# Expert rank inputs on column halves, a weight piece outside its ring, and a gate activation in two halves

## What was changed

It has three parts.

1. Down's rank inputs: the weight tile of one expert, 128x64, was padded with zeros to 128x128, and the two experts of a pair added into the same 128 PSUM rows. Now it is 128x64, and the first expert writes PSUM rows 0 to 63, the second rows 64 to 127, in turn. The matmuls stay 44 for a pair of experts, 512 columns each.
2. The last piece of the output projection (chunk 3, piece 3) has a place of its own (HOMEW) and is loaded before the pieces of chunk 1. It was in the ring's slot that chunk 2's last piece holds.
3. The experts' gate tile is activated in two instructions of 512 columns, each with a `ready` and a `free` of its own. Where the set was last a gate's, the next tile starts when the first half is free, and waits for the second ahead of its second matmul.

```diff
-                a = np.zeros((KB_I, 128, 128), np.float32)
-                a[:, :, h * 64:h * 64 + 64] = gf(ins, "L0_ffn_down_qa", f).reshape(64, II).T.reshape(
-                    KB_I, 128, 64)
-                return a.transpose(1, 0, 2).reshape(128, KB_I * 128)
-            P.append((("dqa", p, h), 128, KB_I * 128, dqa))
+                a = gf(ins, "L0_ffn_down_qa", f).reshape(64, II).T.reshape(KB_I, 128, 64)
+                return a.transpose(1, 0, 2).reshape(128, KB_I * 64)
+            P.append((("dqa", p, h), 128, KB_I * 64, dqa))
...
-                s.take(("g", f, m))
+                s.take(("g", f, m), 2, 2)
...
+        HOME_W = at("HOMEW", 2560, BF16, O_XB + 24576)
...
+        def wait_half(e, key):
+            e.wait_ge(free[S.of[key][0]], S.of[key][2] - 1)
...
             for c in range(NC_):
-                for i in range(4):
-                    load(("wo", c, i), ("wo", c, i) if i < 3 else
-                         ("wo", c, 3) if c < NC_ - 1 else ("wo3", NT - 1))
+                if c == 1:
+                    e.wait_ge(lr_ready, KB_H)
+                    load(("wo", NC_ - 1, 3))
+                for i in range(4 if c < NC_ - 1 else 3):
+                    load(("wo", c, i), ("wo", c, i) if i < 3 else ("wo", c, 3))
...
                     for n0 in halves:
+                        if second and k == 0 and n0:
+                            wait_set(e, key)
...
                     for h in (0, 1):
                         wait_piece(e, ("dqa", p, h))
-                        buf, o, _ = where["dqa", p, h]
-                        for k in range(KB_I):
-                            e.wait_ge(gu_ready, gu_nth(2 * p + h, k))
-                            for n0 in (0, HALF):
-                                mm = e.matmul(PS[s][:, n0:n0 + HALF], buf[:, o + k * 128:o + k * 128 + 128],
+                    for k in range(KB_I):
+                        e.wait_ge(gu_ready, gu_nth(2 * p + 1, k))
+                        for n0 in (0, HALF):
+                            for h in (0, 1):
+                                buf, o, _ = where["dqa", p, h]
+                                mm = e.matmul(PS[s][h * 64:h * 64 + 64, n0:n0 + HALF],
+                                              buf[:, o + k * 64:o + k * 64 + 64],
                                               gu_(2 * p + h, k)[:, n0:n0 + HALF],
-                                              start=(h == 0 and k == 0), stop=(h == 1 and k == KB_I - 1))
+                                              start=(k == 0), stop=(k == KB_I - 1))
...
+                            before = S.prev[key]
+                            if before[0] == "g" and before[1] != "s":
+                                wait_half(e, key)
+                                wait_piece(e, key)
+                                tile(key, key, KB_D, xe, end=False, second=True)
...
-                                if n0:
+                                if n0 or w == "g":
                                     mm.then_inc(ready[s], 1)
...
-                    e.activation(gu_(f, m), ps(key)[:, 0:T], AF.Silu).then_inc(free[S.of[key][0]], 1)
+                    s, n = S.of[key][0:2]
+                    e.wait_ge(ready[s], n - 1)
+                    e.activation(gu_(f, m)[:, 0:HALF], PS[s][:, 0:HALF], AF.Silu).then_inc(free[s], 1)
+                    e.wait_ge(ready[s], n)
+                    e.activation(gu_(f, m)[:, HALF:T], PS[s][:, HALF:T], AF.Silu).then_inc(free[s], 1)
```

More of the change, by code:

```diff
@@ L159, in __init__, with take @@
         self.of = {}
-    def take(self, key, readers=1):
+        self.last = [None] * 4
+        self.prev = {}
+    def take(self, key, readers=1, parts=1):
         s = self.n % 4
@@ L164, in take @@
         before = self.free_n[s]
-        self.ready_n[s] += 1
+        self.prev[key] = self.last[s]
+        self.last[s] = key
+        self.ready_n[s] += parts
         self.free_n[s] += readers
@@ L343, in build_kernel @@
         homex_in = [sem("homex_in%d" % i) for i in range(4)]
+        homew_in = sem("homew_in")
         x0_in = [sem("x0_in%d" % i) for i in range(8)]
@@ L413, in build_kernel @@
                     landed[key] = (homel_in[key[2]], 16)
+                elif key == ("wo", NC_ - 1, 3):
+                    where[key] = (HOME_W, 0, None)
+                    landed[key] = (homew_in, 16)
                 else:
@@ L610, in eng_tensor, with tile @@
         def eng_tensor(e):
-            def tile(key, wkey, kb, rhs, start=0, stop=None, halves=(0, HALF), end=True, per_k=None):
+            def tile(key, wkey, kb, rhs, start=0, stop=None, halves=(0, HALF), end=True, per_k=None,
+                     second=False):
                 s = S.of[key][0]
@@ L885, in eng_tensor @@
                             key = (w, f, m)
-                            wait_set(e, key)
-                            wait_piece(e, key)
-                            tile(key, key, KB_D, xe, end=False)
+                            before = S.prev[key]
[3 more added lines that the diff above has]
+                                tile(key, key, KB_D, xe, end=False, second=True)
+                            else:
+                                wait_set(e, key)
+                                wait_piece(e, key)
+                                tile(key, key, KB_D, xe, end=False)
                         if m == 0:
@@ L1018, in eng_scalar @@
                     key = ("g", f, m)
-                    wait_ready(e, key)
-                    e.activation(gu_(f, m), ps(key)[:, 0:T], AF.Silu).then_inc(free[S.of[key][0]], 1)
+                    s, n = S.of[key][0:2]
[3 more added lines that the diff above has]
+                    e.activation(gu_(f, m)[:, HALF:T], PS[s][:, HALF:T], AF.Silu).then_inc(free[s], 1)
             for t in range(NT):
```

## What the kernel has to compute

```python
def _fused_linear(x, W, qa, qb, scale, w):
    out = x @ W.T
    a = jnp.einsum('th,krh->tkr', x, qa)          # 8 x 8 = 64 rank inputs
    b = jnp.einsum('tkr,khr->tkh', a, qb)
    mix = jnp.einsum('tkh,tk->th', b, w)
    return out + scale[None, :] * mix
...
    xe = x + w @ muW.T                            # the mask, 2048 wide
    gate = jax.nn.silu(_fused_linear(xe, gW, gqa, gqb, gs, w))
    up = _fused_linear(xe, uW, uqa, uqb, us, w)
    return _fused_linear(gate * up, dW, dqa, dqb, ds, w)   # I = 1408, H = 2048
...
return jnp.einsum('bsh,ho->bso', left * right, Wo) + bo    # 2560 -> 2048
```

## The kernel as it stood

| what | value |
| --- | --- |
| time, median of 3 runs (range) | 3881.72 us (3881.5 to 3882.38) |
| the profiled execution: its time, its span | 3917.71 us, 3916.2 us |
| spans of the cores | 3870.5 to 3916.2 us |
| TensorE (PE) matmuls: busy | 3843.2 us, 98% of the span, 17,770 matmuls |
| VectorE (DVE), ScalarE (ACT) busy | 1009.9 us, 671.9 us |
| DMA, mean over the span | 90 GB/s written to the core's memories |

### One profiled run, no edit

One profiled execution on the slowest core, in us unless ns is written; L12 is line 12 of the kernel. 1 busy time (PEld: TensorE's weight loads), 2 busy tenths in 40 slices (PEclk: granted clock), 3 DMA queues, 4 the chain that ended last, 5 costly groups with the idle time before them and its releaser, 6 DMA issues.

```text
span 3916.2 us, 42260 instructions; the slowest of 8 cores (3870.5 to 3916.2 us)
## 1 busy us (share of the span) xinstructions
PE 3843.2 (98%) x17770; PEld 1699.9 (43%) x17770; DVE 1009.9 (26%) x1184; ACT 671.9 (17%) x643; POOL 306.5 (8%) x574
## 2 busy tenths in 40 slices
PE   7999999999999999999999999999999999999999
PEld 3444444444444444444444444444444444444444
DVE  2522345333222421122211122211212112122114
ACT  1335553455410321000000000000000000000001
POOL 1000000000000000000000000001000010000000
PEclk8889999999999999999999999999999999999999
DMA  7464445545565544446344645347353455634444
GB/s 111 65 109 74 75 72 78 81 76 79 108 137 81 114 73 80 78 74 123 69 76 81 127 76 112 72 76 140 64 122 66 82 107 98 123 67 76 78 84 125
DMA packets 94416, 353.16 MB, mean 90 GB/s; under 512 B 10510, under 2 KB 14862, under 8 KB 88342
## 3 DMA queue, kind: packets, MB, share of 16 engines
q0 software_dynamic: 84064, 293.38, 45.2%
q1 hardware_dynamic: 10166, 57.07, 4.6%
HBM read 631.02 MB, written 12.73 MB: 164 GB/s over the span
## 4 chain that ended last, share of the span: by engine, by line
PE 94%; DVE 2%; ACT 2%; issue 1%; DMA 1%; DVEq 0%; POOL 0%; ACTq 0%; POOLq 0%
PE PS L620 67%; PE PS L855 18%; PE PS L683 3%; PE PS L640 2%; PE PS L896 1%; PE PS L810 1%; PE PS L839 1%; ACT GU L1020 1%; DVE ACC L1101 1%; PE PS L823 1%; DMA HOMEL<-wstream 1%; PE PS L709 0%; DVE XB L1230 0%; ACT L1003 0%; DVE GU L1191 0%
## 5 line engine op out<-in xcount | busy, mean ns | idle before, releaser
L620 PE MATMUL PS<-XA,RINGF 128*128 128x512 bf16 x4224 | 921.9, 379 | 6.4 <-ACT GU L1020 6.4
L620 PE MATMUL PS<-U,RINGA 128*128 128x512 bf16 x3200 | 711.4, 387 | 0.0
L620 PE MATMUL PS<-XB,RINGF 128*128 128x512 bf16 x2944 | 642.8, 379 | 6.5 <-ACT GU L1020 6.5
L620 PEld LDWEIGHTS PS<-XA,RINGF 128*128 128x128 bf16 x4224 | 408.9, 98 | 510.3 <-issue 24.9
L620 PEld LDWEIGHTS PS<-U,RINGA 128*128 128x128 bf16 x3200 | 317.9, 99 | 393.3 <-issue 67.5
L620 PEld LDWEIGHTS PS<-XB,RINGF 128*128 128x128 bf16 x2944 | 284.6, 98 | 362.6 <-issue 24.9
L855 PE MATMUL PS<-RINGF,GU 128*128 128x512 bf16 x1672 | 365.9, 380 | 16.4 <-DVE XB L1230 9.3
L620 PE MATMUL PS<-XA,RINGA 128*128 128x512 bf16 x1664 | 377.6, 392 | 0.0
L511 POOL DMA_DIRECT2D RINGF<-wstream x352 | 188.0, 537 | 2363.4 <-PE PS L896 1191.6
L1101 DVE TENSOR_TENSOR ACC<-ACC,PS 128x1024 f32<-128x1024 f32 (+1 forms) x104 | 118.2, 1136 | 709.4 <-PE PS L823 494.5
L1020 ACT ACTIVATE GU<-PS 128x1024 bf16<-128x1024 f32 x44 | 45.1, 1025 | 1386.7 <-PE PS L896 1386.7
(11 more groups left out here) (146 smaller groups left out, 1999.8 us busy)
## 6 DMA issues: line engine op xcount, KB each, us to landing
RINGF<-wstream POOLq DMA_DIRECT2D x304, 512.0 KB, 6.4
RINGA<-wstream POOLq DMA_DIRECT2D x96, 640.0 KB, 7.1
RINGA<-wstream POOLq DMA_DIRECT2D x52, 512.0 KB, 6.2
XB<-x1t SPq DMA_DIRECT2D x16, 1024.0 KB, 15.1
RINGF<-wstream POOLq DMA_DIRECT2D x40, 384.0 KB, 4.6
XA<-x1t SPq DMA_DIRECT2D x12, 1024.0 KB, 15.2
ACC<-xn SPq DMA_DIRECT2D x8, 1024.0 KB, 31.2
out<-ACC SPq DMA_DIRECT2D x8, 1024.0 KB, 3.8
```

The source lines that it names most:

```text
L620: mm = e.matmul(PS[s][:, n0:n0 + HALF], buf[:, o + k * 128:o + k * 128 + 128], rhs(k)[:, n0:n0 + HALF], start=(k == 0), stop=(k == kb - 1 ...
```

## Expected

TensorE was taken to bound the kernel. Gate 10, projection 5 and rank inputs 18 us, minus 1 us, were given as a gain of 32 to 34 us, so 3848 us, 8 times in 10 between 3837 and 3864.

## On the chip

Faster: a run takes 0.98% less time than it did.

The changed kernel takes 3843.8 us (executions of 3843.4 and 3844.3 us), the kernel before 3882.0 us (3881.5 to 3882.4): 38.2 us less, a ratio of 0.9902 with a 95% interval of 0.9878 to 0.9925. The forecast was 3848 us, between 3837 and 3864.

What follows compares the result with a forecast made beforehand.

Steps and rivals of the forecast that it cites:

- the three places that the time would come from: TensorE's gate waits, about 10 us; its wait for the output projection's last piece, about 5 us; Down's rank-input matmuls, 18 us.
- 1 us taken off: Masks after Down's rank inputs: they need x1t, whose reload has 5 us less to land; 1 us deducted from the gain.
- upper case: Whole kernel: gain near 40 us with nothing left of the gate waits and nothing lost to the reload.
- Rank inputs: Down's rank inputs: overlapping column halves make 44 matmuls take 22 slots, 4.75 us; gain 4.6 us per pair, 18 us.
- The strongest way to a slower kernel: Rank inputs: column halves don't overlap and 176 matmuls each show a 0.1 us weight load, 17 us more, ending at 3884 us.
- The gate activation: Experts' gate tiles: activating in halves removes most of TensorE's 12.9 us wait, 32 times about 0.40 us; gain about 10 us.
- 0.1 us each: Tile after a gate: the second half ends close to when the second matmul wants its bank, leaving 0.1 us per tile.
- just over 0.5: Gate activation: each half takes just over 0.5 us, where the whole activation ran 1.02 us.
- The projection's piece: Output projection: TensorE's single 5.4 us wait for the last weight piece goes; gain about 5 us.

## Looking back

### Why the prediction was right, and which of its terms was off

The change made the kernel 38.2 us faster, 3882.0 to 3843.8 us, where 34 us were forecast. The main cause is that the rank-input matmuls of two experts now run at the same time in the two column halves of TensorE's array: the 44 matmuls of a pair of experts take 4.87 us and took 9.50, which is 18.5 us for four pairs. With this part alone put back as it was, the kernel took 3860.6 us, and the mean span of the cores rose by 19.0 us. The second cause, 14.9 us, is that the next tile no longer waits for the whole gate activation. The third, 4 to 5 us, is the output projection's last weight piece being there in time; it was read from traces alone. The forecast was right about the three places that the time would come from. Its terms add up to 32 us, and it took 34, the upper end of its own 32 to 34, without giving a reason; most of the 6 us between 32 and 38.2 are 4.9 us of the gate and 1 us taken off for nothing. Its upper case, "near 40" with nothing left of the gate's waits, does not follow from its terms either: 12.9, 5.4 and 18.4 us are 36.7.

- Rank inputs, forecast at 18 us. Right, and for the reason given. That column halves would overlap was an inference from row halves, four low-rank matmuls in 0.54 us, and no trace had shown it by then. In the changed kernel a matmul of each expert starts every 0.22 us, and the stretch is 22 times 0.216 plus 0.12 us. That it is the overlap and not the smaller tile was shown by running the same 64-column matmuls one expert after the other: 8.78 us for a pair and 3859.3 us for the kernel. The Trainium skill, page "TensorE: Matmul & The Clock Gate", section "Measured speedup vs the span model" of Part 3, gives 2.38 times for three column tiles of 32. No run here has three; two tiles of 64 columns gave 9.50 / 4.87 = 1.95 times.
- The strongest way to a slower kernel, 3884 us, was that the halves would not overlap and that each of the 176 matmuls would also show a weight load of 0.1 us. It did not come. The loads are hidden even so: the pairs, with two loads each, keep a pace of 0.22 us, and so do single matmuls of 64 columns.
- The 1 us taken off because the reload of x1t, which the masks read, might hold them was not needed. The masks start 0.31 us after the start of the last rank-input matmul, and TensorE's wait ahead of Down's first matmul is 2.04 us with and without the change: it is for VectorE's work behind the rank inputs, which moved forward with them.
- The gate activation was the mis-sized term: 10 us forecast, 14.9 us in the stretches, and 15.5 us of time when it alone was put back. The forecast took the 12.9 us of the waits view as all that could be had, 0.40 us each time. But the distance between starts, from the four mask matmuls to the next tile, was 1.44 us where four matmuls take 0.86: 0.58 us were lost, 18 us in 32 times. The view counts an idle time from a matmul's recorded end, which is modelled; the same view showed 12.9 us in the kernel that lost 15.5 us. The Trainium skill, page "Perfetto Trace Analysis", section "Tensor Engine Instruction (MATMUL, LD_WEIGHTS)", says that the profiler estimates a matmul's end. The trace agrees with it as far as it can: all 120 matmuls of one projection chunk that read the ring are recorded at the same 379 ns on one core of the changed kernel, and the pace is 216 ns.
- That 0.1 us each would stay, for the second matmul's wait for the second half, was right. The second weight load of the next tile comes 0.38 us after the first and not 0.22. From one tile pair's low-rank matmuls to the next it is 15.40 us where masks lie between, and 14.46 us without masks plus 0.86 for four matmuls are 15.32: 0.08 us are left. Before the change it was 15.88 us, so 0.48 of 0.56 us are gained. The halves took 0.60 us each, where "just over 0.5" was forecast.
- The projection's piece, forecast at 5 us from a wait of 5.4 us, gave 5.0 us on the core followed here, 79.3 to 74.3 us from the last chunk's first matmul to the router. That the two numbers meet is partly luck. The wait was worth 5.6 us by the starts of matmuls, and 2.9 us at half clock behind it went as well; but TensorE now reaches ScalarE's first normalized rows too early and waits 1.8 us longer for them, and on this core the clock falls behind that wait and costs 1.7 us. The forecast had neither. On three other cores the stretch gave 4.8, 4.6 and 1.7 us; the old wait had been 3.1 us on the last of them. No kernel was run with this part alone put back.

### What to carry to other kernels

Where two matmuls each need only 64 output rows, let them write different halves of the PSUM rows and put them next to each other in the instruction order. Here 44 of them took 4.87 us that way, 9.50 us when each was padded with zeros to 128 columns, and 8.78 us when all of one half came ahead of all of the other. Price a stall of TensorE by the distance between starts of matmuls less the known pace, not by the idle time that the waits view shows: here that view gave 0.40 us for 0.58. Where one engine must hand a PSUM set back within some tenths of a us, release it bank by bank and let the next tile wait for the second bank only ahead of the matmul that writes it: of 14.9 us here, 10.6 went when the next tile waited for both banks. And when a wait is taken away, ask what the engine runs into next: a wait of 5.4 us that went here brought one of 2.3 us closer behind it.

### What the runs showed that was not expected

Matmuls do not always start in the order of the program. With all 22 matmuls of the first expert written ahead of those of the second, in the other half of the array, the second expert's first one started at 2115.53 us and the first expert's last three at 2115.74, 2115.96 and 2116.17 us. It is the same in all four pairs on all eight cores. The Trainium skill, page "TensorE: Matmul & The Clock Gate", section "The mechanism" of Part 3, says that matmuls start and end in strict program order; this trace differs from it for the starts, across two column halves.

Behind the same wait of 2.04 us ahead of Down's first matmul the granted clock sometimes falls and sometimes does not. Windows of core 7 behind that wait (stretch, its length, TensorE busy and matmuls, granted clock, DMA share, GB/s), pair 0 before the change, then pairs 0 and 1 after it:

```profile
2137.50:2140.90 3.40, 3.33 (x10) 0.59 1.02 241
```
```profile
2121.40:2124.90 3.50, 3.46 (x17) 1.00 1.04 268
```
```profile
2638.10:2641.50 3.40, 3.36 (x9) 0.56 1.05 273
```

A granted clock near 0.6 in a stretch means that most of it ran at 1.2 GHz and the rest at 2.4. Down's first chunk then takes 44.50 us and not 42.82, 1.7 us more. On core 7 this fell on two of three pairs both before and after, so it is not in the 38.7 us added up above. It does shift comparisons by a few us. Told by the 1.7 us in the length of the stretch behind the wait, the clock fell in 16 of 24 places (three pairs on eight cores) in the changed kernel, in the kernel whose next tile waited for both halves of the gate on 3 of 24, and in the one with the whole gate activation on 23 of 24. What decides it was not found.
